# Twelve sparse groups moved from the first three count tables to the last five of eight in a graph network

## The edit

One list is changed. Its first eight numbers are the sparse groups that go beside tables 0 to 7; their sum stays 45, and the rest of the list stays as it was. Within a table the groups lie at equal distances, so those that remain move as well: the first group of table 0 comes at pair 4 of 16 instead of pair 1.

```diff
-        SHARE = [(w, 1, n) for w, n in enumerate((8, 7, 6, 5, 5, 5, 4, 5))] + [(UNROLLED, 4, 20), (UNROLLED + 8, 4, 15), (FAR_WIN, 2, 5)]
+        SHARE = [(w, 1, n) for w, n in enumerate((2, 3, 4, 6, 7, 7, 8, 8))] + [(UNROLLED, 4, 20), (UNROLLED + 8, 4, 15), (FAR_WIN, 2, 5)]
```

## What the kernel has to compute

```python
h = jnp.maximum(_layernorm(x), 0.0) @ lin_w.T + lin_b
for i in range(3):
    m = h @ weight[i]
    agg = jax.ops.segment_sum(m[src], dst, num_segments=12500)
    h = gru_cell(agg, h, w_ih, w_hh, b_ih, b_hh)
return x + h
```

## The kernel as it stood

| What | Value |
|---|---|
| time, median of three runs | 4648.55 us (4645.23 to 4649.48) |
| profiled execution: time / span | 4646.62 us / 4644.9 us |
| TensorE busy | 4156.8 us, 89% of the span |
| VectorE busy | 2278.7 us, 49% |
| GpSimd busy | 2936.2 us, 63%, of it 2840.2 us in 2700 gathers |
| tables 2 to 10 finish their third round in the 10 us from | 550, 610, 660, 700, 750, 790, 830, 870, 910 us |

### Its profile

One profiled execution on the slowest core, in us unless ns is written; L12 is line 12 of the kernel. 1 busy time (PEld: TensorE's weight loads), 2 busy tenths in 40 slices (PEclk: granted clock), 3 DMA queues, 4 the chain that ended last, 5 costly groups with the idle time before them and its releaser, 6 DMA issues.

```text
span 4644.9 us, 86825 instructions
## 1 busy us (share of the span) xinstructions
PE 4156.8 (89%) x29913; PEld 2793.4 (60%) x29913; DVE 2278.7 (49%) x4771; ACT 1105.7 (24%) x2235; POOL 2936.2 (63%) x2905
## 2 busy tenths in 40 slices
PE   3356899989999999998799999999978999999998
PEld 1232455555666666666566667666655666666666
DVE  3459999877776566557522222232331222222223
ACT  4240223323444444444301111111110000000001
POOL 5205777888765555530277777777757777777776
PEclk8559999999999999999899999999989999999999
DMA  6344334443554455444688878787859887878785
GB/s 169 96 132 120 102 117 142 143 135 126 178 170 169 175 178 188 166 178 135 204 265 243 247 236 246 232 244 230 245 180 286 241 243 231 244 229 242 227 243 168
DMA packets 389592, 899.75 MB, mean 194 GB/s; under 512 B 93705, under 2 KB 242826, under 8 KB 381334
## 3 DMA queue, kind: packets, MB, share of 16 engines
q1 hardware_dynamic: 193272, 555.11, 35.2%
q0 software_dynamic: 133968, 275.85, 22.1%
q10 hardware_dynamic: 62000, 64.02, 4.9%
HBM read 660.96 MB, written 233.75 MB: 193 GB/s over the span
## 4 chain that ended last, share of the span: by engine, by line
PE 71%; DVE 13%; issue 5%; POOL 3%; ACT 2%; DMA 2%; SPq 2%; DVEq 1%; ACTq 1%; POOLq 0%
PE pair L927 33%; PE ps_misc L883 15%; PE sums L871 8%; PE pair L903 8%; DVE oh_s L1601 6%; DVE ol_s L1601 2%; PE pair L946 2%; PE pair L947 2%; SPq L657 1%; POOL rows_s L762 1%; PE pair L950 1%; PE pair L951 1%; POOL aggT L747 1%; DMA rows_s<-table,idx 1%; DMA win_s<-counts 1%
## 5 line engine op out<-in xcount | busy, mean ns | idle before, releaser
L762 POOL DMA_INDIRECT rows_s<-table,idx x2700 | 2840.2, 1052 | 1479.0 <-issue 805.6
L927 PE MATMUL pair<-parts_s,win_s 128*128 128x384 bf16 x9800 | 1695.0, 330 | 28.0 <-DMA win_s<-counts 28.0
L927 PEld LDWEIGHTS pair<-parts_s,win_s 128*128 128x128 bf16 x9800 | 960.6, 99 | 639.0 <-DMA win_s<-counts 30.9
L903 PE MATMUL pair<-oh_s,ol_s 128*128 128x392 bf16 (+1 forms) x4286 | 715.4, 301 | 129.1 <-DVE oh_s L1601 113.6
L1601 DVE TENSOR_TENSOR oh_s<-iota_w,keys 128x1568 bf16<-128x1568 f16 (+2 forms) x751 | 819.8, 1092 | 0.0
L1548 DVE TENSOR_TENSOR aggT<-aggT,sums 128x128 f32 x540 | 154.7, 286 | 1072.6 <-PE sums L871 1027.3
L871 PE MATMUL sums<-onehot_s,rows_s 128*128 128x128 bf16 x8100 | 551.4, 222 | 106.5 <-DMA rows_s<-table,idx 70.3
L871 PEld LDWEIGHTS sums<-onehot_s,rows_s 128*128 128x128 bf16 x8100 | 504.7, 99 | 176.1 <-issue 93.5
L903 PEld LDWEIGHTS pair<-oh_s,ol_s 128*128 128x128 bf16 x4286 | 377.4, 98 | 370.1 <-DVE oh_s L1601 139.5
L1601 DVE TENSOR_TENSOR ol_s<-iota_w,keys 128x512 bf16<-128x512 f16 (+3 forms) x751 | 404.1, 538 | 314.1 <-PE pair L903 309.6
L883 PE MATMUL ps_misc<-parts_s,win_s 128*128 128x384 bf16 x2450 | 452.0, 328 | 0.0
(11 more groups left out here) (175 smaller groups left out, 2114.1 us busy)
## 6 DMA issues: line engine op xcount, KB each, us to landing
win_s<-counts SPq DMA_DIRECT2D x700, 448.0 KB, 5.6
counts<-win_s SPq DMA_DIRECT2D x25, 3136.0 KB
counts<-aggT SPq DMA_DIRECT2D x25, 3136.0 KB
rows_s<-table,idx POOLq DMA_INDIRECT x2700
parts_s<-table SPq DMA_DIRECT2D x21, 1344.0 KB, 14.2
oh_s<-state ACTq DMA_DIRECT2D x150, 125.0 KB, 2.6
table<-raw ACTq DMA_DIRECT2D x100, 187.5 KB
state<-oh_s ACTq DMA_DIRECT2D x100, 125.0 KB, 3.4
```

Of the source, the lines that this page charges most:

```text
L762: pool.indirect_dma_start(rows[:, k, j, :], None, table, bass.IndirectOffsetOnAxis(ap=idx[:, k, j:j + 1], axis=0)).then_inc(s_got[k], 16)
L903: t = nc.tensor.matmul(pair[m % 2][:, j * 512 + at:j * 512 + at + n], ol_s[:, buf, q, :], oh_s[:, buf, q * n:(q + 1) * n], start=first, st ...
L927: t = nc.tensor.matmul(bank[:, 0:PARTS * P], window[:, b, :], parts[:, b, :], start=(b == 0), stop=(b == BLOCKS - 1))
```

## Measured

The kernel now needs 1.1% more time.

The changed kernel took 4696.04 us (median of five runs, 4693.08 to 4699.67) against 4645.23 us for the kernel before beside it on the same chip. The ratio is 1.0109, with a 95% interval of 1.0098 to 1.012: 51 us slower. The profiled execution, the shortest of the five, has a span of 4691.4 us against 4644.9. Instruction counts are the same (86825), and the busy time of each engine differs by less than 10 us: no work was added, so the loss is waiting.

What follows compares the result with a forecast made beforehand. VectorE was taken to bound through table 5, then nearly full TensorE and GpSimd's gathers. About 25 us gain, against 4 plus 8 to 12 us engine work and 20 to 35 us gathers: about 13 us slower, 4661 us, range 4634 to 4690.

Steps and rivals of the forecast that it cites:

- gain in tables 0 to 2: First round, tables 0 to 2: twelve groups removed, waits given back; gain about 25 us.
- the gathers would starve tables 6 and 7: Tables 6 and 7: eight groups each want 5 us a group, against the 8 us that GpSimd's gathers take.
- idle time of GpSimd in earlier tables can't be stored: Tables 0 to 2: what GpSimd leaves idle there can't be stored in five buffers; no separate size.
- VectorE's work: Tables 0 to 2: twelve groups removed, each 0.49 + 0.28 us of full VectorE; gain 9 us.
- the starved stretch of table 2: Table 2, from 580 us, VectorE 16.81 us of 25 busy: gives back perhaps 8 us.
- a later first group in table 0: Table 0: starting its first group later gains perhaps 8 us, an estimate.
- The loss behind table 3: Tables 3 to 7: added engine work, plus 20 to 35 us because gathers take longer than the work itself.
- engine work: Added groups: five where VectorE is full, 4 us; seven where TensorE is, 8 to 12 us.
- later tables would not give it back: Tables after 7: they stand at the same gather limit, so they don't give the loss back; no separate size.
- The other side of the forecast: Tables 6 and 7: gathers at about 1 us each, no starving, 4638 us; no chance of its own given.

## Looking back

### Why the forecast had the direction right and the size wrong

The forecast was 13 us slower, from about 25 us of gain in tables 0 to 2 against 32 to 51 us of loss behind them (by the middles of its terms 16.5 rather than 13); measured were 51 (ratio 1.0109, 1.0098 to 1.012). At the marks the gain was 7.5 us and the loss 59.6. So about half of the miss is a gain that didn't come, and half a loss that was put too low.

**The main cause** is the number of gather instructions that GpSimd has to issue from table 3 on, above all beside tables 6 and 7. Sixteen groups need 80 gathers; in the changed kernel these kept GpSimd occupied for all of the 120.3 us from table 6 to table 8 (about 1.5 us each with the 0.30 us between two), where the kernel before, with nine groups, took 79.6 us. Tables 3 to 5 were no reserve: from table 3 to table 8 GpSimd had no pause, 178 gathers in 260.4 us, where the kernel before left it 27.8 us of waiting for free buffers. With one gather a group instead of five, and every matmul, one-hot and addition left in place, the new list cost 4624.7 us and the old one 4620.3: 4.4 us are left of 51, no more than the runs scatter. Neither rows nor bytes set this pace: with 16 of the 128 rows a gather still took 0.84 us instead of 0.95 and the new list was still 41.7 us above the old; with a third of the bytes the kernel took 4693.9 us.

**That the gathers would starve tables 6 and 7** was forecast, at 7.5 to 8 us a group; that mechanism was right, and so was the price (178 gathers, 35.6 groups, in 260.4 us are 7.3 us a group). Moving groups into tables 6 and 7 from tables 3 to 5 alone, with tables 0 to 2 as they were, cost 39.4 us.

**That idle time of GpSimd in earlier tables can't be stored** was right as well. In that same run GpSimd was busy 5.07 of 25 us while table 4 was built, and TensorE still waited 20.7 us for rows between the marks of tables 6 and 8: the indices are handed over three groups ahead and there are five buffers, so idle time further back does not help.

**The gain in tables 0 to 2** was put at about 25 us: 9 of VectorE's work, 8 from the starved stretch of table 2 and 8 from a later first group in table 0, for which no measured row was named. This is the first step that failed: measured are 7.5 us at table 3. That is most of VectorE's work and nothing from the two waits. Table 0 had no wait to give back: in both traces GpSimd gathers its first three groups from 351 to 373 us, and TensorE's first matmul for a group stands at 396.7 us before and at 420.1 after. Table 2's wait stayed: TensorE waited 6.0 us for rows there instead of 5.9, and the marks of tables 2 and 3 still lie 58.1 us apart instead of 60.6. Fewer groups did not shorten it: with them each gather became longer, 10.9 to 12.2 us for three in a row where before they took 6.3 to 9.3, beside a VectorE without a gap (last section). That it is a wait for gathers is shown by the runs with one gather a group, where the two marks lie 51.0 us (new list) and 52.2 us (old list) apart.

**The loss behind table 3** was put at 32 to 51 us, of which 12 to 16 were for engine work. This is the second term that was mis-sized. From table 3 to table 8 the kernel took 260.4 us instead of 214.2, and to table 10 another 92.4 instead of 79.0: 59.6 us in all. With one gather a group the stretch from 3 to 8 took 221.7 us with the new list and 213.2 with the old, so engine work accounts for 8.5 of the 46.2 us and gathers for 37.7, where 20 to 35 were forecast; from 8 to 10 both lists took 80.5 us, so all of that loss is gathers. The forecast counted the loss only up to table 8 and said that later tables would not give it back; in fact tables 8 and 9 added 13.4 us, since GpSimd came to them without a pause and the chain still waited for rows, 6.93 us at 869 and 10.40 us at 911. In the kernel before, the first long wait for rows behind table 2 came at 949 us.

**The other side of the forecast**, gathers at about 1 us each as at 680 us, has its condition half met: the median in tables 6 and 7 was 0.95 us, but the mean was 1.23 (98.8 us for 80), since 29 of the 80 took 1.45 to 2.07 us. Even at 0.95 plus 0.30 us, 80 gathers would need 100 us, 20 more than the two tables took before. How much of the loss is due to the longer gathers was not isolated: no run takes the lengthening away and leaves the number.

**The clock** went with the waits: from 740 to 815 us, where TensorE stood waiting for rows, the mean granted clock was 0.80 to 0.86 of full speed by stretches of 25 us, and with one gather a group it was 1.00 in the same three. What the lower clock cost by itself was not separated; it is part of what the gathers cost.

### What to carry to other kernels

Work that needs an engine with its own pace, here five gathers a group, has to be spread by that engine's pace: 80 us of table time hold about 50 gathers of 1.5 us, whatever room the other engines have. How long an uneven spread is forgiven hangs on the queue ahead (three groups here; read from the kernel, no run changed it), so compare each table's demand with its own length, not with the sum of the round. Before an expected gain is taken from a wait, find what the wait is for and what will end it: in table 2 fewer groups went with longer gathers, and the wait stayed.

### What the runs showed of the hardware that was not expected

What a gather costs GpSimd hardly depends on its size: the median beside tables 6 and 7 was 0.95 us for 128 rows of 768 B, 0.95 for 128 rows of 256 B and 0.84 for 16 rows of 768 B, with 0.30 us between two. It does depend on the stretch: in the kernel before, the median beside tables 6 and 7 was 1.46 us.

In table 2 gathers took up to 12.23 us, and the times point to VectorE. The timeline of the changed kernel in table 2, GpSimd (start, length, line, operation, idle before):

```profile
560.24 10.91 POOL L762 DMA_INDIRECT rows_s<-table,idx  x1 [9.02 <-PE sums L871]
571.46 12.22 POOL L762 DMA_INDIRECT rows_s<-table,idx  x1 [0.30 <-issue]
583.99 12.23 POOL L762 DMA_INDIRECT rows_s<-table,idx  x1 [0.30 <-issue]
596.53 2.88 POOL L762 DMA_INDIRECT rows_s<-table,idx  x1 [0.30 <-issue]
599.71 0.94 POOL L762 DMA_INDIRECT rows_s<-table,idx  x1 [0.30 <-issue]
```

The same stretch on VectorE, the breaks in its train of one-hot operations:

```profile
570.26 0.28 DVE L1548 TENSOR_TENSOR aggT<-aggT,sums 128x128 f32 x1
...
582.79 0.28 DVE L1548 TENSOR_TENSOR aggT<-aggT,sums 128x128 f32 x1
...
595.32 0.28 DVE L1548 TENSOR_TENSOR aggT<-aggT,sums 128x128 f32 x1
```

The gathers end at 571.15, 583.68 and 596.22 us, 0.9 us after each start of a group's addition. Between those, VectorE runs one-hot comparisons without a gap, which read two operands from SBUF, the on-chip memory; the addition reads one of its two from PSUM, where TensorE leaves its sums. Once VectorE itself has to wait (6.9 us from 599.1 us on), a gather takes 0.94 us again. So in this table fewer groups meant fewer breaks: in the kernel before, with additions at 569.35, 575.91 and 585.46, the gathers took 6 to 9 us. The same holds in the traces of all eight kernels of this case: 26 gathers of table 2 that took 4.9 us or more end 0.78 to 0.92 us after the start of an addition, and with 16 rows the delay is 0.79 us instead of 0.90, as a gather alone takes 0.84 instead of 0.95. That the addition is what lets the gather through is still read from a coincidence of times; no run isolated it. Nor is it settled why tables 0 and 1, where VectorE is as full, show gathers of 1.2 to 1.9 us for the most part, and some of 3.5 to 8.4 that end at no addition. In the kernel before, at 685 to 692 us, five gathers took 0.95 to 1.09 us beside a train of the same two comparisons, without a gap too, but with 1568 columns in the longer one where table 2 has 1960.

The Trainium skill, "SBUF — State Buffer", section "Who interferes with whom", says that a VectorE instruction with two inputs in SBUF contends with a GpSimd instruction that reads SBUF, and that one with at most one SBUF input, outside VectorE's modes that take both ports, does not. The trace of table 2 agrees in direction: 12.2 us beside the first kind, an end 0.9 us after the start of one of the second. The gathers of 0.95 us at 685 to 692 us do not follow from that rule alone. The same section of the Trainium skill says that a probe did not see `tensor_tensor` stall DMAs; here VectorE ran nothing but `tensor_tensor` while the gathers took 12.2 us, so for gathers the measurement decides, as far as a coincidence can.
